# The companion's short matmuls in another order, and the second group read in eight slices

### What does this kernel compute?

```python
result = jnp.einsum('bsd,od->bso', x, base_weight) + base_bias
A = lora_A_w[adapter_ids]                      # one adapter of rank 16 for each sequence
Bw = lora_B_w[adapter_ids]
h = jnp.einsum('bsd,brd->bsr', x, A)
lora_out = jnp.einsum('bsr,bor->bso', h, Bw)
return x + result + lora_out                   # x is 32 x 128 x 2048, float32
```

### What was edited?

In the first group chunks 0 and 1 alone are done by plain matmuls on both column halves (three chunks before); chunks 2 and 3 are done plainly on the half without the companion. Then come their high-by-low matmuls on the other half, and behind the companion's wait their wide ones, each pair followed by two short matmuls of an earlier chunk. The second group is read as eight slices of 256 KB, X and Y in turn, and both slices of a half are waited for. ScalarE and VectorE split X's first half of group 1 ahead of the companion of group 0; the companion of group 1 comes after the first half of Y on ScalarE, and one step later on VectorE. GpSimd makes the row numbers of the gathers in one operation instead of two, and those of B after the first gathers of A.

```diff
+PLAIN = 2
-            def load_second(h):
+            def load_second(k):
                 for n, name in enumerate(("X1", "Y1")):
-                    sp.dma_start(raw[name][:, 1, 2 * h:2 * h + 2], second_halves[h, n]).then_inc(half_in[name, h], DMA)
+                    sp.dma_start(raw[name][:, 1, k], second_slices[k, n]).then_inc(half_in[name, k // 2], DMA)
...
-            for h in range(2):
-                load_second(h)
+            for k in range(GC):
+                load_second(k)
...
-            nc.gpsimd.tensor_tensor(rows_sb[:], ids_sb[:, 0], ids_sb[:, 1], ALU.mult).then_inc(rows_ready, 1)
+            nc.gpsimd.tensor_scalar(rows_sb[:, 0:TILES], ids_sb[:, 0, 0:TILES], float(P), ids_sb[:, 2, 0:1],
+                                    ALU.mult, ALU.add).then_inc(rows_ready, 1)
             gp.wait_ge(rows_ready, 1)
-            nc.gpsimd.tensor_tensor(rows_sb[:], rows_sb[:], ids_sb[:, 2], ALU.add).then_inc(rows_ready, 1)
-            gp.wait_ge(rows_ready, 2)
             gather_a(0)
+            nc.gpsimd.tensor_scalar(rows_sb[:, TILES:], ids_sb[:, 0, TILES:], ids_sb[:, 1, TILES:TILES + 1],
+                                    ids_sb[:, 2, TILES:TILES + 1], ALU.mult, ALU.add).then_inc(rows_ready, 1)
...
                 if product == "P1":
-                    act.wait_ge(half_in[name, h], DMA)
+                    act.wait_ge(half_in[name, h], 2 * DMA)
...
                 for x_h in x_halves(g, h):
-                    wait_operand(product, "X", q, x_h)
-                    x_high(g, 2 * x_h, 2)
-                if h == 0 and product in H_PRODUCTS:
+                    if (g, x_h) != (1, 0):
+                        wait_operand(product, "X", q, x_h)
+                        x_high(g, 2 * x_h, 2)
+                if h == 0 and g != 1 and product in H_PRODUCTS:
                     a_high(g)
                 for w_h in w_halves(g, h):
                     wait_operand(product, "Y", q, w_h)
                     w_high(g, 2 * w_h, 2)
+                if h == 0 and g == 1:
+                    a_high(g)
...
+            act.wait_ge(half_in["X1", 0], 2 * DMA)
+            x_high(1, 0, 2)
             a_high(0)
...
+            split_x(1, 0)
             a_low(0)
...
                         for h in x_halves(s + 1, split_part(s, u)):
-                            split_x(s + 1, h)
+                            if (s + 1, h) != (1, 0):
+                                split_x(s + 1, h)
...
-                    if u == (1 if s == group_of("P2", 1) else 0) and PRODUCTS[(s + 1) // GROUPS_OF] in H_PRODUCTS:
+                    a_unit = 1 if s in (0, group_of("P2", 1)) else 0
+                    if u == a_unit and PRODUCTS[(s + 1) // GROUPS_OF] in H_PRODUCTS:
                         a_low(s + 1)
...
             def first_group():
 
                 for k in range(GC):
-                    halves_now = (0, 1) if k < GC - 1 else (1,)
+                    halves_now = (0, 1) if k < PLAIN else (1,)
...
+                for r in range(RT):
+                    for k in range(PLAIN, GC):
+                        high_low(0, r, k, r // 2)
                 pe.wait_ge(a_lo_done, 2)
                 for r in range(RT):
-                    wide(0, r, GC - 1, r // 2, False, False)
-                    for k in range(GC - 1):
-                        did = only_h(r, k)
+                    for k in range(PLAIN, GC):
+                        high_high(0, r, k, r // 2, False)
+                        low_high(0, r, k, r // 2, False)
+                        did = only_h(r, k - PLAIN)
                     did.then_inc(unit_done, 1)
```

More of the change, by code:

```diff
@@ L153, in product_of, with lora_kernel @@
     return PRODUCTS[n // RT // GROUPS_OF]
-def lora_kernel(nc, xT, wT, first_slices, second_halves, a_rows, b_rows, ids, row_mask, out):
+def lora_kernel(nc, xT, wT, first_slices, second_slices, a_rows, b_rows, ids, row_mask, out):
     f32, f32r, i32 = mybir.dt.float32, mybir.dt.float32r, mybir.dt.int32
@@ L364, in _ @@
             for name in ("X1", "Y1"):
-                gp.wait_ge(half_in[name, 1], DMA)
+                gp.wait_ge(half_in[name, 1], 2 * DMA)
+            gp.wait_ge(rows_ready, 2)
             gather_b(0)
@@ L865, in build_program @@
     out = nc.dram_tensor("out", (ROWS, COLS), mybir.dt.float32, kind="ExternalOutput").ap()
-    xT, wT, first_slices, second_halves, a_rows, ids, row_mask = ins
-    lora_kernel(nc, xT, wT, first_slices, second_halves, a_rows, b_rows, ids, row_mask, out)
+    xT, wT, first_slices, second_slices, a_rows, ids, row_mask = ins
+    lora_kernel(nc, xT, wT, first_slices, second_slices, a_rows, b_rows, ids, row_mask, out)
     return nc
@@ L914 @@
             "first_slices": laid(np.stack([xT[0, 0, 0], wT[0, 0, 0]]).transpose(2, 0, 1, 3)),
-            "second_halves": laid(np.stack([xT[0, 0, 1], wT[0, 0, 1]]).reshape(2, P, 2, 2, HALF).transpose(2, 0, 1, 3, 4)),
+            "second_slices": laid(np.stack([xT[0, 0, 1], wT[0, 0, 1]]).transpose(2, 0, 1, 3)),
             "a_rows": laid(a.reshape(ADAPTERS, RANK, 2, CHUNKS // 2, P)[:, :, order]
```

### What did one profiled run look like?

The page is one execution under the profiler, slowest core; times in us unless marked ns, Lnnn a source line. Parts: engine busy times, 40 slices in busy tenths (PEclk is TensorE's granted clock), DMA queues, the critical chain, the costliest instruction groups (busy, mean ns, idle before and its releaser), DMA issues.

```text
span 180.4 us, 3265 instructions; the slowest of 8 cores (178.7 to 180.4 us)
## 1 busy us (share of the span) xinstructions
PE 169.4 (94%) x1137; PEld 157.6 (87%) x1137; DVE 134.0 (74%) x190; ACT 76.6 (42%) x110; POOL 20.2 (11%) x25
## 2 busy tenths in 40 slices
PE   0199999999999999999999999999999999999994
PEld 0199999999999999999999998888888888889883
DVE  1354945365969999999999894899999699993131
ACT  3444752357324691593805315728070350730000
POOL 1830274000040000002400000000140000000000
PEclk9999999999999999999999999999999999999999
DMA  4989999999999548900402997000040011431113
GB/s 67 267 288 341 341 329 301 299 332 335 349 356 330 219 145 203 385 25 0 116 4 76 265 300 294 0 0 0 2 120 0 0 58 58 182 113 57 58 60 116
DMA packets 8095, 30.63 MB, mean 170 GB/s; under 512 B 1296, under 2 KB 1552, under 8 KB 5776
## 3 DMA queue, kind: packets, MB, share of 16 engines
q1 hardware_dynamic: 7056, 27.29, 46.6%
q0 software_dynamic: 1024, 3.15, 6.0%
HBM read 26.23 MB, written 4.19 MB: 169 GB/s over the span
## 4 chain that ended last, share of the span: by engine, by line
PE 88%; DVE 3%; DMA 3%; issue 2%; ACT 1%; SPq 0%; DVEq 0%; ACTq 0%
PE acc L673 14%; PE acc L685 14%; PE acc L677 13%; PE acc L705 11%; PE acc L707 11%; PE acc L706 11%; PE acc L760 7%; DMA raw_Y<-first_slices 3%; PE acc L700 1%; PE acc L697 1%; PE acc L698 1%; PE acc L723 1%; PE acc L726 1%; PE acc L769 1%; DVE raw_X L523 1%
## 5 line engine op out<-in xcount | busy, mean ns | idle before, releaser
L673 PE MATMUL acc<-w_hi,x_hi 128*128 128x288 f32 (+1 forms) x228 | 66.3, 291 | 0.0
L685 PE MATMUL acc<-w_hi,x_lo 128*128 128x272 f32 (+1 forms) x228 | 64.8, 284 | 0.0
L677 PE MATMUL acc<-w_lo,x_hi 128*128 128x256 f32 x228 | 63.9, 280 | 0.0
L391 ACT ACTIVATE x_hi<-raw_X 128x1024 fp32r<-128x1024 f32 (+1 forms) x30 | 29.9, 1000 | 45.3 <-PE acc L707 25.0
L486 DVE TENSOR_TENSOR x_lo<-raw_X,x_hi 128x1024 fp32r<-128x1024 f32 (+1 forms) x30 | 34.3, 1151 | 15.5 <-ACT x_hi L391 15.4
L673 PEld LDWEIGHTS acc<-w_hi,x_hi 128*128 128x128 f32 x228 | 43.0, 189 | 0.0
L677 PEld LDWEIGHTS acc<-w_lo,x_hi 128*128 128x128 f32 x228 | 42.9, 188 | 0.0
L685 PEld LDWEIGHTS acc<-w_hi,x_lo 128*128 128x128 f32 x228 | 42.9, 188 | 0.0
L491 DVE TENSOR_TENSOR w_lo<-raw_Y,w_hi 128x1024 fp32r<-128x1024 f32 (+1 forms) x30 | 34.4, 1151 | 9.2 <-ACT w_hi L395 9.2
L705 PE MATMUL acc<-w_hi,x_hi 128*128 128x512 f32 x88 | 34.7, 394 | 0.0
L707 PE MATMUL acc<-w_hi,x_lo 128*128 128x512 f32 x88 | 34.5, 392 | 0.0
(11 more groups left out here) (56 smaller groups left out, 124.4 us busy)
## 6 DMA issues: line engine op xcount, KB each, us to landing
raw_X<-xT SPq DMA_DIRECT2D x10, 1024.0 KB, 22.3
raw_Y<-wT SPq DMA_DIRECT2D x8, 1024.0 KB, 17.6
out<-stage SPq DMA_DIRECT2D x15, 256.0 KB, 2.3
raw_X<-first_slices SPq DMA_DIRECT2D x4, 256.0 KB, 6.6
raw_Y<-first_slices SPq DMA_DIRECT2D x4, 256.0 KB, 6.9
raw_X<-second_halves SPq DMA_DIRECT2D x2, 512.0 KB, 11.3
raw_Y<-second_halves SPq DMA_DIRECT2D x2, 512.0 KB, 12.2
out<-stage SPq DMA_DIRECT2D x2, 128.0 KB, 1.7
```

The source lines that it names most:

```text
L391: nc.scalar.activation(x_hi[:, g % 2, k:k + n], what, COPY).then_inc(x_hi_done, 1)
L673: nc.tensor.matmul(acc[:, 2 * r + c, n], x_hi[:, g % 2, k, r * P:(r + 1) * P], w_hi[:, g % 2, k, c, n], start=first, stop=False, skip_grou ...
L677: nc.tensor.matmul(acc[:, 2 * r + c, AC:AC + SUB], x_hi[:, g % 2, k, r * P:(r + 1) * P], w_lo[:, g % 2, k, c * SUB:(c + 1) * SUB], start=F ...
L685: return nc.tensor.matmul(acc[:, 2 * r + c, n], x_lo[:, g % 2, k, r * P:(r + 1) * P], w_hi[:, g % 2, k, c, n], start=False, stop=last, ski ...
```

### How long did it take before?

| what | value |
|---|---|
| time, median of 3 (lowest to highest) | 182.06 us (181.97 to 182.32) |
| the profiled execution's own time | 181.92 us |
| its span on the slowest core | 180.4 us |
| TensorE busy (matmuls) | 169.4 us, 94% |
| VectorE busy | 134.0 us, 74% |
| ScalarE busy | 76.6 us, 42% |
| TensorE's share of the chain that ended last | 88% |

### What was expected?

TensorE was taken to bound the kernel, so instructions removed from its opening pass through to the end. The likeliest sum was 182.06 - 0.85 = 181.2 us, 181.25 with a little loss; range 180.9 to 181.8 us.

### Faster or slower?

New time over old: 1.0261, so slower.

The changed kernel takes 186.84 us (median of 6 runs, 186.52 to 187.48); the kernel before takes 182.19 us (median of 6, 181.71 to 182.62). The ratio is 1.0261, with a 95% interval of 1.0233 to 1.0289: 4.65 us slower, where 181.25 us was forecast.

A forecast was written before the change was run, and what follows sets the result against it.

The forecast's parts named there:

- just in time: First group, companion's wait: companion complete at about 19.5 us, TensorE's need near 19.8 us.
- a pause costs its own length: TensorE at the companion's wait: standing still longer than it saved gives 182.6 us; no clock term was summed.
- the 0.85 us saved: TensorE's first group: 112 matmuls instead of 120, eight short ones fewer giving 0.88 us, perhaps 0.03 taken back.
- The strongest slower case of the prediction: X's first half over 1.5 us late, companion behind it, TensorE pausing: 182.6 us; slower by over 0.2% had chance 0.07.
- the companion's need as 19.8 us: TensorE's first group: the part behind the companion's wait begins about 0.5 us earlier, near 19.8 instead of 20.39 us.
- estimated at 16.6 us: Second group's reads: X's first half lands at 16.6 us, behind an additional 256 KB.
- The 1.66 us per 512 KB: Second group's reads: transfer pace used to count back from the last half's arrival at 20.82 us.
- four more widened matmuls: TensorE's first group: four more widened matmuls take back perhaps 0.03 us of the 0.88 us.
- the prediction's clause that a later operand moves along with TensorE: VectorE takes its pace from TensorE at 51.09 us, after 1.30 us idle; the operand of 58.02 us moves along.
- its exception, a transfer that then binds: Later in the kernel: a transfer may bind instead of TensorE's pace and hold back 0.4 us.
- The chain through X and the companion: ScalarE and VectorE, from X's first half to companion: 16.65 + 1.05 + 0.05 + 1.25 + 0.5, about 19.5 us.
- Interleaving the short matmuls: TensorE's first group: nothing was expected from the interleaving alone.

### Why was the prediction wrong?

**Main cause.** The change puts X's first half of the second group ahead of the first group's companion (the adapter's columns beside the weight's) on ScalarE and VectorE. TensorE, which needs the companion earlier than before, then stands still for 0.3 to 2.2 us, and after nine of the twelve pauses of 1.0 us or more in two profiles its clock falls from 2.4 to 1.2 GHz for about 7 or 10 us. One core so hit is enough, since the slowest core is the time. With the companion alone put first again, everything else of the change kept, the kernel took 182.53 us where the changed one took 187.32 us and the kernel before 182.60 us on the same chip. Two steps of the prediction failed: that the companion would be ready just in time, 0.3 us ahead of its need, and that a pause costs its own length and nothing behind it.

**The clock is the larger half, and it was not in the sum.** On the slowest core of the profile after (core 4), TensorE idled 2.16 us up to 20.71 us; from about 21.0 to 31.2 us the granted clock was 0.50, and full afterwards. A block of four matmuls behind the companion took 0.89 us there (21.33 to 22.22) and 0.48 at the full clock (21.14 to 21.61, with the pause filled): 8 blocks lost about 3.0 us, some 17 following matmuls at 0.21 instead of 0.12 us about 1.6. So 2.2 of pause and 4.6 of clock, less the 0.85 us saved, make 5.95. This core's first operands came 0.2 us sooner than in the profile before, and its opening had 16 matmuls at 0.21 us instead of 24 (the third eight took 1.11 us from 10.79 us on, where before they took 1.79 from 11.02 on), which is worth another 0.7. That leaves about 5.0, and its span grew by 5.5 us (179.7 to 185.2): the sum closes to about half a microsecond. The strongest slower case of the prediction, a pause longer than the saving, was named rightly and priced at 182.6 us, with the pause at its own length alone: that was the step that failed, since the clock behind the pause was put at nothing and measured 4.6 us. Even with the pause at its full 2.2 us that price would be 182.06 - 0.85 + 2.2 = 183.4 us, and 186.84 was measured. Twelve useless matmuls in the pause, with the companion as late as ever, brought 187.32 down to 183.17 us. The Trainium skill, "TensorE: Matmul & The Clock Gate", Part 1, says of this gate that "the default state is throttled, and activity releases the throttle"; the trace agrees, with 1.00 before the pause, 0.50 after it and 1.00 again at 32 us under dense work.

**"Just in time" was reckoned on the wrong core.** The prediction took the companion's need as 19.8 us from the core whose first operands came last, after 8.2 us, because that core was the slowest before. The others had theirs at 7.0 to 7.5 us in that same trace, while X's first half landed no sooner for them (15.1 to 17.3 us, and 15.7 on that core). On core 4 after, TensorE was ready at 18.55 us, 1.25 us ahead of the estimate: its first operands came 1.0 us sooner, and it had 16 slow matmuls in the opening where that core had 22. The kernel before already showed how thin the margin was: one core (core 6, first operands at 7.0 us) waited 0.7 us for its companion.

**X's first half was estimated at 16.6 us and began to be converted at 17.77.** The 1.66 us per 512 KB fits the core that it was counted back on, where the halves landed 1.5 to 1.9 us apart; it is no schedule for the slices. In the profile after X's first half landed at 17.0 to 18.4 us on the eight cores (mean 17.5, and 15.9 with the halves before). On core 4 the transfer of X's second slice was issued at 6.47 us and landed 11.2 us later, the companion's last rows landed at about 17.1 us (issued at 8.26, 8.8 us to landing), and X came after them. Add 1.25 on one side and about 1.2 on the other, and a margin of 0.3 us becomes a pause of 2.2. The case that the prediction named asked for X more than 1.5 us late; 1.2 was enough, since the need came earlier too. Reading halves again with X still ahead left pauses of up to 1.6 us, so the slices worsen it at most; the companion ahead, with the slices kept, has none.

**The saving was about right in size; that it reaches the end is not shown.** Eight matmuls fewer were summed to 0.85 us. Rows at the full clock give about 0.8: four matmuls fewer ahead of the companion, 0.12 each, and 3.8 us behind its wait (18.52 to 22.30, with the companion first) instead of 4.1 (19.77 to 23.85, in the kernel before). The sum took four more widened matmuls; there are eight more, and these rows hold them. TensorE's new order alone, in the kernel before, gave 190.24 against 191.40 us on a chip with a lower clock, and the change with the companion first gave 190.37 there. On the chip with the full clock the latter stood at 0.9994 of the kernel before (0.9944 to 1.0043), which neither shows a gain of 0.8 us nor rules it out. In its profile the slowest core had no wait but the first; it got its first operands only after 8.9 us, and its matmuls started 0.21 us apart until 15.0 us, where the slowest core of the profile before had 8.2 and 13.0. On three other cores TensorE, now earlier, waits 0.6 to 1.4 us near 34, 59 and 69 us, behind transfers that ScalarE or VectorE had to wait for. There the prediction's clause that a later operand moves along with TensorE failed, and its exception, a transfer that then binds, came true with more than the 0.4 us allowed.

**What held.** The chain through X and the companion was summed to 2.85 us and took 2.80 (17.77 to 20.57). Interleaving the short matmuls costs little of itself: four matmuls of 288, 272, 32 and 16 columns took 0.48 us, 0.12 each. The second group's slices, with the companion first, cost nothing that shows in the time.

**What stays open.** Pauses of 1.0, 1.2 and 1.5 us on three cores left the clock full, while 1.1 and 1.3 us on others brought it down; length alone doesn't decide in these runs. Nor was it separated how much longer the slices make the pause on one and the same chip; X's first half landed about 1.6 us later on average than with the halves before, and other parts of the change may have a share in that.

### What carries over to other kernels?

Before an operation is moved ahead of another in an in-order queue, compare the arrival of its operand with that of the one it delays, on every core and not only on the slowest: here a companion that lay ready waited for a transfer. A new wait of TensorE in a dense stretch is to be priced with the clock that follows it, here 4.6 us for a pause of 2.2; so read the granted clock of each core first, and try useless work in the pause as a test. And a saving at the start of a chain can reach the end only as far as the transfers and the other engines' chains come forward with it.

### What did the runs show of the hardware that was not expected?

- A single pause of 1.1 to 2.2 us after some ten microseconds of dense matmuls was followed, on nine cores of two profiles, by 0.50 of the clock for about 7 or 10 us, although TensorE was busy again at once. On some cores the fall came only 1.4 to 2.5 us after the work had begun again: the one with 1.4 us of pause worked from 20.5 us on, had 0.97 from 21 to 22 us and 0.50 from 22 us.
- The same kernel, the one before, took 182.60 us on one chip and 191.40 on another, where its variants show granted clocks of 0.81 to 0.92 over long stretches with no pause near them. The Trainium skill, "TensorE: Matmul & The Clock Gate", Part 1, states a peak-current limit of 13/16 of the clock, which is 0.81, when three or more cores of a die run dense matmuls; the 0.81 of 40 to 60 us on that chip agrees with it, and the 0.998 to 1.000 of all eight cores in the profile of the kernel before doesn't.
- The time to first operands differs by up to 2.0 us between cores and runs (6.8 to 8.9 us), more than the whole saving that was at stake. The opening's matmuls start 0.21 us apart, as at 0.50 of the clock, and then 0.12; in the profile before that changes at 10.8 to 13.0 us, depending on the core.
